# Expert rows added straight into the output, with a second table summed in by one accumulating transfer

## The diff under test

The two tables become the output itself (even tiles) and `odd_tab` (odd tiles). Tiles alternate to the end. The read of both tables, VectorE's sums and the five stores are gone. In their place GpSimd, once both tables are complete, issues one direct transfer from `odd_tab` to `out` that adds as it writes. The spare rows and the two transfers that filled them are gone too: a padding slot's index is now out of bounds, and its row is left out.

```diff
-        add_tab = [nc.dram_tensor(f"add_tab{b}", [N + 128, D], F32).ap() for b in range(2)]
+        odd_tab = nc.dram_tensor("odd_tab", [N, D], F32).ap()
+        add_tab = [out, odd_tab]
...
-        def table_of(p):
-
-            return (p % 2, p // 2) if p < ALONE else (0, p - ALONE // 2)
...
-        def load_back(eng, b):
-
-            eng.wait_ge(s_added[b], 16 * (ALONE // 2 if b else ETILES - ALONE // 2))
-            eng.wait_ge(s_eo, EMOST * 10)
-            for n in range(GROUPS):
-                eng.dma_start(back[:, b, n, :, :], flat(add_tab[b], n)).then_inc(s_back[n], 16)
...
-            for b in range(2):
-                sp.dma_start(add_tab[b][N:N + 128, :], x_in[0:128, :]).then_inc(s_sums, 16)
...
-            load_back(sp, 0)
-            for n in range(GROUPS):
-                sp.wait_ge(s_total, n + 1)
-                sp.dma_start(flat(out, n), back[:, 0, n, :, :]).then_inc(s_outst, 16)
-            sp.wait_ge(s_outst, 16 * GROUPS)
...
-                to, count = table_of(p)
-                wait_if(pool, s_added[to], 16 * count)
+                wait_if(pool, s_added[b], 16 * (p // 2))
                 nc.gpsimd.indirect_dma_start(
-                    add_tab[to], bass.IndirectOffsetOnAxis(ap=sidx[:, p:p + 1], axis=0),
-                    yo[:, b, :], None, compute_op=ALU.add).then_inc(s_added[to], 16)
+                    add_tab[b], bass.IndirectOffsetOnAxis(ap=sidx[:, p:p + 1], axis=0),
+                    yo[:, b, :], None, bounds_check=N - 1, oob_is_err=False, compute_op=ALU.add).then_inc(s_added[b], 16)
...
-            pool.wait_ge(s_sums, 16 * (2 * NC + 2 + GROUPS))
+            pool.wait_ge(s_sums, 16 * (2 * NC + GROUPS))
...
+            for b in range(2):
+                pool.wait_ge(s_added[b], 16 * ((ETILES + 1 - b) // 2))
+            nc.gpsimd.dma_start(out[:, :], odd_tab[:, :], max_dma_last_dim=8000, accum_op=ALU.add).then_inc(s_outst, 16)
+            pool.wait_ge(s_outst, 16)
...
-                wait_if(act, s_added[table_of(p - 2)[0]], 16 * (p // 2))
+                wait_if(act, s_added[b], 16 * (p // 2))
...
-            load_back(act, 1)
...
-            for n in range(GROUPS):
-                to = back[:, 0, n, :, :].rearrange("p a d -> p (a d)")
-                dve.wait_ge(s_back[n], 32)
-                v.tensor_tensor(to, to, back[:, 1, n, :, :].rearrange("p a d -> p (a d)"), ALU.add).then_inc(s_total, 1)
```

More of the change, by code:

```diff
@@ L62 @@
 XD = 6
-ALONE = 32
 EMOST = -(-CAP // TB)
@@ L269, in build @@
         hT = hidden_rows(128, [2, 2, 128])
-        back = carve(region)(128, [2, GROUPS, 4, 250])
         ps = ctx.enter_context(nc.psum_tensor("ps", [128, 8, 512], F32))
@@ L381, in build @@
         s_at = sem("s_at")
-        s_back = [sem(f"s_back{n}") for n in range(GROUPS)]
-        s_total = sem("s_total")
         s_outst = sem("s_outst")
```

## What the kernel has to compute

```python
x = x + gnn(layernorm(x), ...)                       # [1250, 512] float32
# top-2 gating over 16 experts, with a capacity per expert
expert_inputs = einsum('bnd,bnec->ebcd', layernorm(x), dispatch)
hidden = relu(einsum('ebcd,edh->ebch', expert_inputs, w1))      # 512 -> 256
expert_outputs = einsum('ebch,ehd->ebcd', hidden, w2)           # 256 -> 512
x = x + einsum('ebcd,bnec->bnd', expert_outputs, combine)
```

## Baseline

| what | value |
|---|---|
| time, median of 3 | 906.1 us (904.94 to 906.47) |
| the profiled execution's own time | 905.86 us |
| its span, first to last instruction | 904.1 us |
| TensorE busy | 766.9 us, 85% |
| VectorE busy | 692.9 us, 77% |
| GpSimd busy | 484.3 us, 54% |
| share of the chain in DMA | 4% |
| transfers, whole span | 119.18 MB, mean 132 GB/s |

### One profiled run, no edit

One profiled execution on the slowest core, in us unless ns is written; L12 is line 12 of the kernel. 1 busy time (PEld: TensorE's weight loads), 2 busy tenths in 40 slices (PEclk: granted clock), 3 DMA queues, 4 the chain that ended last, 5 costly groups with the idle time before them and its releaser, 6 DMA issues.

```text
span 904.1 us, 15857 instructions
## 1 busy us (share of the span) xinstructions
PE 766.9 (85%) x3850; PEld 413.5 (46%) x3850; DVE 692.9 (77%) x2042; ACT 421.2 (47%) x1115; POOL 484.3 (54%) x499
## 2 busy tenths in 40 slices
PE   0777489999999999999999999998967499999970
PEld 0652144444444444444444444445645466666640
DVE  8999559999999999999999999997654522222212
ACT  0579545555555555555555555554343012222220
POOL 9100277777777777777777777740000236655620
PEclk9988879999999999999999999999978589999995
DMA  9239233344444444444444433461562188666658
GB/s 215 63 115 264 64 101 100 109 130 135 135 127 123 122 123 122 123 130 132 128 133 136 140 99 99 99 107 47 166 216 80 37 237 206 128 124 126 121 109 301
DMA packets 57734, 119.18 MB, mean 132 GB/s; under 512 B 10091, under 2 KB 25151, under 8 KB 57415
## 3 DMA queue, kind: packets, MB, share of 16 engines
q0 software_dynamic: 28560, 69.91, 32.0%
q1 hardware_dynamic: 27865, 46.09, 16.8%
q10 hardware_dynamic: 1272, 2.73, 0.9%
HBM read 88.76 MB, written 25.22 MB: 126 GB/s over the span
## 4 chain that ended last, share of the span: by engine, by line
DVE 43%; PE 29%; issue 14%; DVEq 4%; DMA 4%; ACT 2%; POOL 1%; ACTq 0%; SPq 0%; POOLq 0%
PE ps L1549 7%; PE ps L1568 6%; DVE big L1072 6%; DVE big L1064 6%; DVE big L1097 5%; DVE big L1076 5%; DVE big L1070 5%; PE ps L1406 3%; PE ps L1392 3%; DVE big L1083 2%; DVE big L1067 2%; ACT big L784 2%; DMA add_tab<-big,sidx 2%; PE ps L1536 2%; DVE big L1014 1%
## 5 line engine op out<-in xcount | busy, mean ns | idle before, releaser
L1392 PE MATMUL ps<-wf,big 128*128 128x512 f32 x370 | 205.2, 637 | 10.2 <-DVE big L1050 8.0
L818 ACT ACTIVATE big<-big 128x128 f32<-128x128 f32 x555 | 176.8, 390 | 76.6 <-DVE big L1067 76.6
L1406 PE MATMUL ps<-big,onehot 128*64 128x256 f32 x1480 | 200.5, 391 | 11.8 <-ACT big L818 8.7
L639 POOL DMA_INDIRECT big<-node_tab,big x185 | 177.8, 961 | 57.2 <-issue 52.4
L629 POOL DMA_INDIRECT big<-edge_tab,idx x144 | 146.9, 1020 | 55.1 <-issue 30.5
L1406 PEld LDWEIGHTS ps<-big,onehot 128*64 128x64 f32 x1480 | 93.8, 136 | 155.1 <-issue 131.1
L1097 DVE TENSOR_TENSOR big<-big,ps 128x512 f32 x185 | 125.2, 677 | 0.4 <-DVE big L1097 0.4
L674 POOL DMA_INDIRECT big<-y_tab,eidx x35 | 34.3, 980 | 126.9 <-DVE eidx L1256 116.5
L1072 DVE TENSOR_TENSOR big<-ps,big 128x384 f32<-128x384 f32 x185 | 101.2, 547 | 0.0
L683 POOL DMA_INDIRECT add_tab<-big,sidx x35 | 55.4, 1583 | 68.2 <-ACT big L908 57.2
L629 POOL DMA_INDIRECT big<-edge_tab,idx_all x41 | 42.4, 1035 | 91.7 <-DVE idx_all L1039 79.5
(11 more groups left out here) (247 smaller groups left out, 1081.8 us busy)
## 6 DMA issues: line engine op xcount, KB each, us to landing
big<-in_L_ffn_w_dram SPq DMA_DIRECT2D x32, 512.0 KB, 5.1
big<-zero SPq DMA_DIRECT2D x1, 5120.0 KB, 31.3
big<-node_tab,big POOLq DMA_INDIRECT x185
add_tab<-zero SPq DMA_DIRECT2D x5, 500.0 KB
big<-add_tab ACTq DMA_DIRECT2D x5, 500.0 KB, 6.9
big<-add_tab SPq DMA_DIRECT2D x5, 500.0 KB, 5.4
out_dram<-big SPq DMA_DIRECT2D x5, 500.0 KB, 5.1
edge_tab<-big SPq DMA_DIRECT2D x1, 2380.0 KB
```

Source lines behind the costliest of these rows:

```text
L639: nc.gpsimd.indirect_dma_start(xg[:, slot, :, :].rearrange("p a c -> p (a c)"), None, node_tab, bass.IndirectOffsetOnAxis(ap=rec_u[:, m4, ...
L818: ins = nc.scalar.activation(msg[:, t, 5 + i, :], msg[:, t, 8, :], ACT.Copy, scale=rec[:, m4, t, R_U + i:R_U + i + 1])
L1392: mm(ps[:, t % 2, :], h[:, b, 128 * t:128 * t + 128], wf2[:].rearrange("p g c -> p (g c)"), start=True, stop=False)
L1406: ins = mm(ps[COLS * half:COLS * half + COLS, 2 + t, 256 * part:256 * part + 256], lanes, msg[:, t, 4 * half + 2 * part:4 * half + 2 * par ...
```

## A guess before measuring

TensorE was taken to set the pace up to about 870 us. Last add landed 881.2 + issue 0.7 + transfer 21.0 = 902.9 us of span; with 2.0 us of median over span, 904.9 us, range 896 to 915.

## Timing with the edit

New time over old: 0.9927, so faster.

| | before | after |
|---|---|---|
| time, median | 906.3 us (904.94 to 906.73) | 900.1 us (898.48 to 900.44) |
| ratio of the times | | 0.9927, 95% interval 0.9914 to 0.9941 |
| span of the profiled execution | 904.1 us | 898.7 us |
| rows moved by GpSimd's queue | 69.91 MB | 68.43 MB, the last transfer's 2.56 MB included |

The kernel became 0.73% faster, 6.2 us by the medians and 5.4 us by the two profiled spans. GpSimd's queue moved 1.48 MB less although it carries 2.56 MB more at the end, so the 35 adds moved 4.04 MB less: about 1,970 padding rows of 2,048 bytes, 44% of the 4,480 slots.

The account below looks back on a forecast made before the run.

Parts of the forecast that it names:

- one of the two equally likely sides: Whole kernel's time: chances of 0.42 faster, 0.16 within 0.2%, 0.42 slower.
- last add landed: Tail: tile 34's add goes out at about 876.8 and lands at 881.2 us, or a little sooner if padding.
- issue of the last transfer: Tail, after the last add: issuing the accumulating transfer takes 0.7 us.
- the transfer until it lands: Tail: the accumulating transfer takes 2.5 us outside the data plus 18.5 us of data, 21.0 us, all exposed.
- from there to the end: After the last transfer: no time counted; the span's sum ends with the transfer at 902.9 us.
- Leaving out padding rows merely eases transfers that TensorE does not wait for: Up to about 870 us: TensorE sets the pace, so the change acts on the last 34 us only.
- at the most 4.4 us: Tail: upper limit from the issue of tile 34's add to its landing; a little sooner if its rows are padding.
- Alternation gives back 7.3 us: Last adds: tile 33 no longer waits for tile 32; the last add lands at 881.2 instead of 888.53, 7.3 us back.
- 2.56 MB of accumulation at 138 GB/s, 21.0 us: Last transfer: rate read from tile 32's add, 0.26 MB in 1.9 us; gives 18.5 us of data plus 2.5 us.
- large elements accumulate at a better rate: Last transfer, faster side: elements of 32,000 bytes instead of 2 KB; 12 us of data would give about 898 us.
- a source in memory costs a second read: Last transfer, strongest slow side: second operand's read does not overlap, 7 to 9 us more, time about 913 us.

## Review

### Why the prediction was right in its range and wrong in its reasons

**Main cause.** The kernel became faster because of the bounds check on the adds, by which padding rows are no longer added. With that one edit made alone in the kernel before, the time fell from 906.2 to 897.7 us (ratio 0.9899, interval 0.9867 to 0.993); the whole change gave 6.2 us. The edit works in two places. In the stage of the experts a tile takes 4.10 instead of 4.28 us in all the kernels that have the check, and 4.28 in both that lack it, whether the tiles alternate to the end or not; the last tile's result was scaled 4.15 us sooner after the change than before. And the last tiles, which hold nothing but padding, have adds that land after 2.69 us instead of 4.4 to 7.9.

**The forecast.** It said 904.9 us, range 896 to 915, nearly a draw; measured were 900.1 us. The time lies in the range, and 0.7% faster was one of the two equally likely sides. That the time came so near is in part luck: of the sum for the span, 902.9 us, each of the terms but the issue was off by more than the sum itself, and they partly cancelled:

| term | forecast | measured | difference |
|---|---|---|---|
| last add landed | 881.2 us | 875.66 us | -5.5 |
| issue of the last transfer | 0.7 us | 0.40 us | -0.3 |
| the transfer until it lands | 21.0 us | 15.1 us | -5.9 |
| from there to the end | 0 | 7.5 us | +7.5 |
| end of the span | 902.9 us | 898.7 us | -4.2 |

**"Leaving out padding rows merely eases transfers that TensorE does not wait for": wrong.** This was the failing step that mattered most. TensorE waits there, though not for a transfer. Ahead of each tile's first product its queue reads from the core's memory where the weights of the tile's expert lie. That read took 917 ns at the median before and 302 ns after; with the bounds check alone in the kernel before it took 300 ns, with the alternation alone 914. With a long read the first of the tile's eight matmuls comes late and takes 467 instead of 382 ns, while the seven others take 379 ns in both; that is 0.16 of the 0.18 us that a tile lost. The long reads fell 2.1 to 2.5 us behind the issue of an add (tiles 8 to 30), while its rows moved; the short ones 1.4 to 1.7 us behind it, and an add's rows begin to move 2.1 us behind its issue. With the check GpSimd issues the add 0.8 us after the scale instead of 0.28. Tiles without padding, which move the same 128 rows in both, have short reads too after the change (298 instead of 948 ns at tile 30), so at these it cannot be fewer rows. This is read from the traces: no run delayed the adds and kept their padding, and why a read is slow beside an add's rows stays open. Four microseconds of the 5.5 by which the last add came sooner are this. The rest is the empty add: the forecast put "at the most 4.4 us", and it took 2.69, though it was issued 0.3 us later behind its scale.

**"Alternation gives back 7.3 us": right for the landing, half of it lost later.** With the alternation alone in the kernel before, the last add landed 4.9 instead of 12.2 us after the last scale, exactly 7.3 us less. But the loads of the two tables had been 13 us apart and now ran together, so the rest of the tail grew from 15.6 to 19.4 us, and the time fell by only 3.2 us (ratio 0.9971, interval 0.9949 to 0.9993). In the changed kernel those loads are gone, so nothing is given back there.

**"2.56 MB of accumulation at 138 GB/s, 21.0 us": too slow by 5.9 us.** The transfer ran mostly at 195 to 223 GB/s. The rate had been taken from one add of 0.26 MB, where each of 16 engines has eight elements to move and late ones weigh heavily: their mean was 228 ns and their median 178. The forecast named two alternatives. One was that large elements accumulate at a better rate. Elements are 8,000 bytes (320 of them), not 32,000; cut into 2,000 bytes the transfer took 17.0 instead of 15.1 us, so this is the smaller part, and the time was 900.8 us, the same, as GpSimd's closing instruction was shorter by nearly as much. The Trainium skill, "DMA: Bandwidth & Descriptors", section "SDMA does more than copy", limits such an addition to 2,048 elements at a time on this chip; 8,000 bytes are 2,000 float32, just below it, but that size is set in the kernel, and no run here tests the limit. The other was that a source in memory costs a second read. It cost no more than one in the core: 175 ns for 2,000 bytes against 178 ns for 2,048. What costs is the addition. As a plain copy, which leaves the sum out, the same transfer took 302 ns an element at the median instead of 615, its data 8.6 us instead of 13.0, and it landed after 10.3 us. The Trainium skill, "Collectives: The Full Stack", section "The bandwidth ceiling: the fold count and why AG ≠ RS ≠ AR", says of the add in a reduce-scatter that it halves the rate because it needs two source reads, not because the add costs cycles. The factor of 2.04 between the medians measured here agrees with the half; the 1.5 over the whole of the data is less, and no run here shows the two reads.

**What the sum left out: the end of the program, 7.5 us.** The forecast let the program end when the last transfer lands. But the last wait stood on GpSimd, and behind it came the DRAIN of 7.13 us that closes GpSimd's program. Before, the DRAIN of 9.04 us began at 883.7 and was over at 892.7, hidden under loads and stores that lasted to 904. With the last wait moved to SyncE the kernel took 895.1 us; the DRAIN then began before the transfer's data and ended 4.0 us after its landing, and the stretch from the last scale to the end fell from 26.5 to 23.2 us. It was not hidden behind the transfer itself: in every run it outlasted the last landing on GpSimd's queue by 4.0 us at the least.

**The new tail did not pay.** With padding rows left out and the alternation, but with the old loads, sums and stores, the kernel took 897.2 us (ratio 0.9912, interval 0.9894 to 0.9931), and the stretch from the last scale to the end was 24.5 us against 26.5 in the changed kernel. The accumulating transfer saves two passes over the data, but its data takes 1.5 times as long as a copy's, wholly exposed, and it puts GpSimd's closing work at the end. The time alone does not settle whether it loses those 2 us, since the intervals overlap.

### What to carry to other kernels

A transfer that no engine waits for can still set an engine's pace. When matmuls change their mean without a wait, look at which of them changed and at what stands ahead of it in the queue, here a small read from the core's memory that took 917 ns beside an add's rows and 302 ns ahead of them. An edit that moves the start of a transfer by half a microsecond changes what it meets. Count a transfer without rows at its fixed time only where the queues are quiet. Take the data of an accumulating transfer as 1.5 to 2 times as long as a copy's, and its rate from a stretch with many elements per engine rather than from one small transfer. When a change makes GpSimd's queue the last thing that runs, add its closing DRAIN to the sum. Waiting for the last transfer on another engine took 3.3 us off the end here; with the last transfer on another queue, as in the kernel before, the DRAIN was over 11 us before the end.

### What the runs showed of the hardware

- An indirect transfer whose indices are all out of bounds moved no row and landed in 2.69 us on quiet queues, but in 6.84 and 6.97 us while 2.56 MB were being loaded on ScalarE's queue.
- A read of one value from the core's memory in TensorE's queue took 302 ns at the median in the changed kernel, where it fell ahead of the rows of an add, and 917 ns in the kernel before, where from the ninth tile on it fell among them.
- GpSimd's closing DRAIN ended 4.0 to 4.2 us after the last landing on its own queue when it had begun before that landing. When it began at the landing it lasted 7.13 us, behind the plain copy 7.34, and behind the 1,280 elements of 2,000 bytes 4.72. What it does in this time stays open.
- A plain copy from memory to memory of 2.56 MB took 10.3 us from GpSimd's issue to its landing. The Trainium skill, "DMA: Bandwidth & Descriptors", section "Anatomy of one DMA — SWDGE (gpsimd) path", gives 2.0 us and the bytes at 436 GB/s, by which an estimate is 7.9 us; the measurement is 2.4 us above it.
